# GAT stage of a four-layer graph kernel: node phase dropped, default rows made beside the edge products, and sending scores taken from a second folded matrix on TensorE

### What does this kernel compute?

```python
h = (x @ W.T).reshape(n, h_, d_)
e_src = jnp.einsum('ehd,hd->eh', h[src], a_src)
e_dst = jnp.einsum('ehd,hd->eh', h[dst], a_dst)
e = jax.nn.leaky_relu(e_src + e_dst, NEG_SLOPE)
e = e * (1.0 + et_emb[edge_type]) * edge_weight[:, None]
...
alpha = e / (e_sum[dst] + 1e-10)
out = jnp.zeros((n, h_, d_), x.dtype).at[dst].add(h[src] * alpha[:, :, None]).reshape(n, h_ * d_)
out = out + x
out = (out - mean(out)) / jnp.sqrt(var(out) + LN_EPS) * ln_gamma + ln_beta
...
x = _layernorm(x + out)              # end of layer 2
x = _layernorm(x + _L3_gnn_ref(...)) # layer 3; for a node without an outgoing edge its term is zero
```

### Which lines change?

`node_gat` is gone. Its work is split in three. While the GAT's edge products run, `DefaultRows` loads every node tile, two to a step, and writes to `x3` the row that a node without a receiving edge gets; a row of `x` has mean zero here, so its first norm needs only a variance, which `node_ffn` keeps in `s.var`. `gat_rows` replaces `weighted_sums`: it gathers the key rows, adds them to the divided sums on TensorE, normalises twice and scatters the finished rows over `x3`, at most 40 tiles. `NormedCopy` loads `x3`, normalises and stores to `out` beside the edge products of layer 3. The sending scores come from 12 small products per tile with a second folded matrix, in place of a multiplication, a reduction and an addition on VectorE.

```diff
-def weighted_sums(nc, s, order, name, values, weights, keys, small=0.0):
+def gat_rows(nc, s, order, name, values, weights, keys, table, out, affine, small):
...
+                t2, t7 = t.back(2), t.back(7)
                 if t.exists(ET):
+                    r = t.slot(8)
...
+                    gather(nc, t, order.key_idx, table, xk[:, r, :], gathered[r])
+                if t2.exists(ET):
+                    if t2.m == 0:
+                        pool.wait_ge(params, 32)
+                    pool.wait_ge(gathered[t2.slot(8)], 16 * t2.turn(8) + 16)
+                    if t2.reuses(4):
+                        pool.wait_ge(y2_done, t2.m - 3)
+                    nc.gpsimd.tensor_tensor(xb[:, t2.slot(4), :], xk[:, t2.slot(8), :], shift[:], ALU.add).then_inc(xb_done, 1)
+                if t7.exists(ET):
+                    scatter_rows(nc, pool, t7, order.final_idx, z, z_done, out, scattered, last=N - 1)
...
+                t2, t3, t4, t5, t6 = (t.back(k) for k in (2, 3, 4, 5, 6))
                 if t.exists(ET):
+                    sums.scale(dve, t)
+                    sums.select(dve, t)
+                if t.known() and t.m == 1:
+                    dve.wait_ge(params, 32)
+                if t2.exists(ET):
+                    dve.wait_ge(sums.summed_z, t2.m + 1)
+                    if not (t2.known() and t2.m == ET - 1):
+                        dve.wait_ge(sums.carried_z, t2.m + 1)
+                    nc.vector.tensor_scalar(rz[:, t2.slot(4), H:2 * H], sums.ps_z[t2.slot(2)][:, 0:H], small, None, ALU.add).then_inc(z_added, 1)
+                if t3.exists(ET):
+                    dve.wait_ge(y_done, t3.m + 1)
+                    n1.chunk(dve, t3, ps_y[t3.slot(2)][:])
+                if t2.exists(ET):
+                    dve.wait_ge(z_added, t2.m + 1)
+                    nc.vector.reciprocal(rz[:, t2.slot(4), 0:H], rz[:, t2.slot(4), H:2 * H]).then_inc(rz_done, 1)
+                if t3.exists(ET):
+                    n1.moments(dve, t3)
+                if t2.exists(ET):
+                    r = t2.slot(4)
+                    dve.wait_ge(rz_done, t2.m + 1)
+                    if t2.reuses(2):
+                        dve.wait_ge(y_done, t2.m - 1)
+                    if not (t2.known() and t2.m == ET - 1):
                         for h in range(2):
+                            dve.wait_ge(sums.carried[h], t2.m + 1)
+                    nc.vector.tensor_tensor(
+                        a[:, t2.slot(2), :].rearrange("p (b h d) -> p b h d", b=2, d=DH), sums.sum_heads(t2),
+                        rz[:, r, 0:H].rearrange("p (b h) -> p b h", b=2).unsqueeze(3).to_broadcast([P, 2, H // 2, DH]), ALU.mult).then_inc(a_done, 1)
+                if t3.exists(ET):
+                    dve.wait_ge(n1.stats_done, 2 * t3.m + 2)
+                    nc.vector.scalar_tensor_tensor(centred[:, t3.slot(2), :], ps_y[t3.slot(2)][:], n1.mv[:, t3.slot(4), 0:1], gain[:],
+                                                   ALU.subtract, ALU.mult).then_inc(centred_done, 1)
+                if t4.exists(ET):
+                    n1.invert(dve, t4)
+                if t5.exists(ET):
+                    dve.wait_ge(y2_done, t5.m + 1)
+                    n2.chunk(dve, t5, y2[:, t5.slot(4), :])
+                if t4.exists(ET):
+                    dve.wait_ge(centred_done, t4.m + 1)
+                    dve.wait_ge(n1.scale_done, t4.m + 1)
+                    dve.wait_ge(xb_done, t4.m + 1)
+                    if t4.reuses(4):
+                        dve.wait_ge(z_done, t4.m - 3)
+                    nc.vector.scalar_tensor_tensor(y2[:, t4.slot(4), :], centred[:, t4.slot(2), :], n1.rs[:, t4.slot(4), 0:1],
+                                                   xb[:, t4.slot(4), :], ALU.mult, ALU.add).then_inc(y2_done, 1)
+                if t6.exists(ET):
+                    n2.invert(dve, t6)
+                if t5.exists(ET):
+                    n2.moments(dve, t5)
+                if t6.exists(ET):
+                    n2.shift(dve, t6)
+            tiles(dve, ET, 6, step, U)
...
+                t3, t5, t6 = (t.back(k) for k in (3, 5, 6))
+                if t.exists(ET) and not (t.known() and t.m == 0):
                     sums.carry(act, t)
+                if t6.exists(ET):
+                    b = t6.slot(4)
+                    if t6.reuses(4):
+                        act.wait_ge(scattered[b], 16 * t6.turn(4))
+                    n2.apply(act, t6, z[:, b, :], y2[:, t6.slot(4), :]).then_inc(z_done, 1)
+                if t3.exists(ET):
+                    n1.root(act, t3)
+                if t5.exists(ET):
+                    n2.root(act, t5)
+            tiles(act, ET, 6, step, U)
 
         @f.block.tensor
         def _(pe):
             def step(t):
+                if t.exists(ET):
+                    sums.sums(pe, t, (a_done, lambda n: n), (a_done, lambda n: n))
+                t = t.back(2)
+                if t.exists(ET):
+                    pe.wait_ge(a_done, t.m + 1)
+                    pe.wait_ge(gathered[t.slot(8)], 16 * t.turn(8) + 16)
+                    if t.reuses(2):
+                        pe.wait_ge(centred_done, t.m - 1)
+                    add_tiles(pe, s, ps_y[t.slot(2)][:], (xk[:, t.slot(8), :], a[:, t.slot(2), :])).then_inc(y_done, 1)
+            tiles(pe, ET, 2, step, U)
...
+class NormedCopy:
...
+    def move(self, sp):
+        def step(t):
+            if t.exists(NT):
+                b = t.slot(8)
+                if t.reuses(8):
+                    sp.wait_ge(self.stored[b], 16 * t.turn(8))
+                sp.dma_start(self.rows[:, b, :], rows(self.source, t.m)).then_inc(self.loaded[b], 16)
+            t = t.back(7)
+            if t.exists(NT):
+                b = t.slot(8)
+                sp.wait_ge(self.applied, t.m + 1)
+                sp.dma_start(rows(self.out, t.m), self.rows[:, b, :]).then_inc(self.stored[b], 16)
+        tiles(sp, NT, 7, step, 8)
...
+    def moments(self, dve, t):
+        r = t.slot(4)
+        for j, n in enumerate(self.pair(t)):
+            dve.wait_ge(self.loaded[n.slot(8)], 16 * n.turn(8) + 16)
+            self.nc.vector.bn_stats(self.st[:, r, j, :], self.rows[:, n.slot(8), :]).then_inc(self.chunked, 1)
+        for j in range(2):
+            dve.wait_ge(self.chunked, 2 * t.m + 1 + j)
+            dve.sem_inc(self.f.passed_dve, 1)
+            self.nc.vector.bn_aggr(self.mv[:, r, j, :], self.st[:, r, j, :]).then_inc(self.averaged, 1)
...
+class DefaultRows:
...
+        def step(t):
+            if t.exists(NT):
+                b = t.slot(4)
+                if t.reuses(4):
+                    sp.wait_ge(self.combined, t.m - 3)
+                sp.dma_start(self.x[:, b, :], rows(self.source, t.m)).then_inc(self.loaded[b], 16)
+            t = t.back(6)
+            if t.exists(NT):
+                b = t.slot(8)
+                sp.wait_ge(self.applied, t.m + 1)
+                sp.dma_start(rows(self.out, t.m), self.y[:, b, :]).then_inc(self.stored[b], 16)
+        tiles(sp, NT, 6, step, 8)
...
+    def prepare(self, pool, t):
+        a, b = self.pair(t)
+        tt = self.nc.gpsimd.tensor_tensor
+        if t.m == 0:
+            pool.wait_ge(self.params, 32)
+        pool.wait_ge(self.loaded[a.slot(4)], 16 * a.turn(4) + 16)
+        if t.reuses(2):
+            pool.wait_ge(self.combined, 2 * (t.m - 1))
+        tt(self.scaled[:, t.slot(2), :], self.x[:, a.slot(4), :], self.gain[:], ALU.mult).then_inc(self.made, 1)
+        for n in (a, b):
+            pool.wait_ge(self.loaded[n.slot(4)], 16 * n.turn(4) + 16)
+            if n.reuses(8):
+                pool.wait_ge(self.stored[n.slot(8)], 16 * n.turn(8))
+            tt(self.y[:, n.slot(8), :], self.x[:, n.slot(4), :], self.shift[:], ALU.add).then_inc(self.made, 1)
...
+    def own_gain(self, dve, t):
+        n = self.pair(t)[1]
+        dve.wait_ge(self.loaded[n.slot(4)], 16 * n.turn(4) + 16)
+        if t.reuses(1):
+            dve.wait_ge(self.combined, 2 * t.m)
+        self.nc.vector.scalar_tensor_tensor(self.own[:], self.x[:, n.slot(4), :], self.r[:, bass.ds(n.m, 1)], self.gain[:],
+                                            ALU.mult, ALU.mult).then_inc(self.own_done, 1)
+
+    def combine(self, dve, t, j):
+        n = self.pair(t)[j]
+        here = self.y[:, n.slot(8), :]
+        dve.wait_ge(self.made, 3 * t.m + 2 + j)
+        if j == 0:
+            self.nc.vector.scalar_tensor_tensor(here, self.scaled[:, t.slot(2), :], self.r[:, bass.ds(n.m, 1)], here,
+                                                ALU.mult, ALU.add).then_inc(self.combined, 1)
+        else:
+            dve.wait_ge(self.own_done, t.m + 1)
+            self.nc.vector.tensor_tensor(here, self.own[:], here, ALU.add).then_inc(self.combined, 1)
+
+    def chunk(self, dve, t, j):
+        dve.wait_ge(self.combined, 2 * t.m + 1 + j)
+        self.nc.vector.bn_stats(self.st[:, t.slot(4), j, :], self.y[:, self.pair(t)[j].slot(8), :]).then_inc(self.chunked, 1)
...
+    def apply(self, act, t):
```

(69 more changed lines are left out.)

### What did one profiled run look like?

One profiled execution on the slowest core, in us unless ns is written; L12 is line 12 of the kernel. 1 busy time (PEld: TensorE's weight loads), 2 busy tenths in 40 slices (PEclk: granted clock), 3 DMA queues, 4 the chain that ended last, 5 costly groups with the idle time before them and its releaser, 6 DMA issues. The chain is left out here.

```text
span 2618.5 us, 41440 instructions
## 1 busy us (share of the span) xinstructions
PE 2184.1 (83%) x10580; PEld 1697.7 (65%) x10580; DVE 1637.1 (63%) x4478; ACT 1192.1 (46%) x2587; POOL 1209.4 (46%) x1030
## 2 busy tenths in 40 slices
PE   4469949996999996996999949977567589999775
PEld 3347738885888884774777738866222178888664
DVE  8758849996322323553799944459799932222397
ACT  3123338897222222332799933324477732222255
POOL 3545326775454442001788735510799622222075
PEclk8679979998999997998999969988899889999855
DMA  2153347775555554114699743423799831112153
GB/s 92 7 170 125 109 150 229 243 246 199 175 174 175 175 172 139 57 60 147 187 265 267 223 144 115 118 91 136 259 357 368 320 121 56 56 60 61 59 178 142
DMA packets 212729, 420.76 MB, mean 161 GB/s; under 512 B 47100, under 2 KB 48860, under 8 KB 211872
## 3 DMA queue, kind: packets, MB, share of 16 engines
q1 hardware_dynamic: 156960, 275.05, 30.7%
q0 software_dynamic: 55680, 144.72, 19.2%
HBM read 284.28 MB, written 148.32 MB: 165 GB/s over the span
## 5 line engine op out<-in xcount | busy, mean ns | idle before, releaser
L642 POOL DMA_INDIRECT qkv_xo<-x_d,other_idx x80 | 76.2, 952 | 442.9 <-PE qkv_ps_tk L631 414.9
L1370 DVE TENSOR_TENSOR qkv_prod<-qkv_ps_k,qkv_q 128x512 f32<-128x512 f32 x80 | 55.3, 692 | 313.0 <-PE qkv_ps_k L624 313.0
L1867 POOL DMA_INDIRECT ffn_x<-edge_out_d,place x80 | 125.8, 1573 | 238.8 <-DMA ffn_x<-x_d 225.2
L1411 ACT ACTIVATE values<-qkv_ps_v 128x512 f32 (+1 forms) x80 | 47.8, 598 | 392.6 <-PE qkv_ps_v L624 392.6
L1057 PE MATMUL agg_ps_r<-agg_v,agg_sel 128*128 128x256 f32 x320 | 132.6, 556 | 52.1 <-DVE agg_a L1192 27.2
L642 POOL DMA_INDIRECT res_g<-edge_out_d,place x80 | 109.9, 1374 | 142.7 <-DMA res_shift<-in_gat_b 127.2
L1359 DVE TENSOR_TENSOR qkv_x_o_lo<-qkv_ps_to,qkv_x_o_hi 128x512 fp32r<-128x512 f32 x80 | 55.3, 691 | 178.2 <-ACT qkv_x_o_hi L1399 178.2
L1604 PE MATMUL res_ps_y<-res_x,packed 128*128 128x512 f32 x160 | 92.4, 660 | 80.5 <-DMA res_x<-x_d 41.1
L942 ACT ACTIVATE agg_hi<-agg_ps_t 128x512 fp32r<-128x512 f32 x80 | 47.9, 599 | 226.7 <-PE agg_ps_t L631 226.7
L1661 POOL TENSOR_TENSOR sage_y<-sage_x,sage_half 128x512 f32<-128x512 f32 x80 | 103.7, 1296 | 84.8 <-ACT sage_z L696 66.3
L456 POOL DMA_INDIRECT table_d<-pay,slot x80 | 105.8, 1323 | 62.9 <-issue 62.9
(11 more groups left out here) (350 smaller groups left out, 7113.9 us busy)
## 6 DMA issues: line engine op xcount, KB each, us to landing
edge_out_d<-agg_o SPq DMA_DIRECT2D x80, 256.0 KB, 2.0
sage_x<-in_x SPq DMA_DIRECT2D x80, 256.0 KB, 3.2
x_d<-sage_z SPq DMA_DIRECT2D x80, 256.0 KB
qkv_nodes<-x_d SPq DMA_DIRECT2D x80, 256.0 KB, 2.9
xb_d<-qkv_nodes SPq DMA_DIRECT2D x80, 256.0 KB, 2.6
ffn_x<-x_d SPq DMA_DIRECT2D x80, 256.0 KB, 4.5
ffn_xb<-xb_d SPq DMA_DIRECT2D x80, 256.0 KB, 3.6
x_d<-ffn_z SPq DMA_DIRECT2D x80, 256.0 KB, 4.2
```

The source lines that it names most:

```text
L642: nc.gpsimd.indirect_dma_start(out=out, out_offset=None, in_=table, in_offset=bass.IndirectOffsetOnAxis(ap=idx[:, t.m:t.m + 1], axis=0)).t ...
L1370: nc.vector.tensor_tensor(prod[:, b, :], ps_k[:], q[:, b, :], ALU.mult).then_inc(k_read, 1)
L1867: nc.gpsimd.indirect_dma_start(out=x[:, r, :], out_offset=None, in_=s.edge_out, in_offset=bass.IndirectOffsetOnAxis(ap=order.place[:, t.m: ...
```

### How fast was the old version?

| what | value |
| --- | --- |
| measured time, median of 3 runs | 2621.41 us (2620.12 to 2621.57) |
| the profiled execution: time, span | 2620.34 us, 2618.5 us |
| PE / DVE / ACT / POOL busy over the span | 2184.1 / 1637.1 / 1192.1 / 1209.4 us |
| GAT sums: first and last division `agg_a` (L1118) | 1760.4 and 1835.0 us |
| GAT node phase: first and last product `res_ps_y` (L1604) | 1850.2 and 2076.9 us |
| layer 3 edge products: first `qkv_ps_q` (L624) | 2108.1 us |

### What did the forecast say?

It took DMA to bound the removed node phase, GpSimd the edge products and VectorE the sums. Terms -250 + 90 + 125 + 16 = -19 us gave 2602 us, range 2550 to 2680.

### What happened to the run time?

New time over old: 1.0457, so slower.

The kernel after the change took 2741.18 us (median of 4 runs, 2739.01 to 2743.43) against 2621.49 us before: slower, at a ratio of 1.0457, 95% interval 1.0439 to 1.0475. The profiled spans are 2741.4 and 2618.5 us, 122.9 us apart.

A forecast was written before the change was run, and what follows sets the result against it.

The forecast's parts named there:

- The node phase removed, -250 us: Node phase between the sums and layer 3: the whole DMA-bound phase goes away, removing some 250 us.
- The edge products, +90 us, bound by GpSimd at 6.6 us per tile: GAT edge products: GpSimd replaces TensorE as bound, 6.6 us per tile against 4.47, about +90 us over 40 tiles and drain.
- waits on loads behind it: GAT edge products: waits on loads come behind GpSimd's bound of 6.6 us per tile; no separate size given.
- TensorE's twelve small passes, about 1.2 us: GAT edge products: twelve more small score passes add about 1.2 us per tile, bringing TensorE to 5.7.
- The sums, +125 us at 4.8 us per tile: GAT sums: VectorE's second norm lengthens tiles to about 4.8 us, with a longer drain, +125 us on about 82.
- The smaller terms, +16 us: Normalised copy hides under layer 3's edge products except an 8 us tail; variance copy and wait in FFN add about 8.
- The strongest way to the other side, 2665 us: New sums: TensorE at 0.50 clock bounds at 6 us or more per tile; with edge-product stalls about 2665; slower overall 0.34.
- The margin of 19 us: Whole kernel: the terms sum to -19 us, so faster, at chance 0.58.

### Why was the prediction wrong?

The prediction named 2602 us (range 2550 to 2680); the kernel took 2741.18. The main cause: what replaced the node phase costs more than the phase did, for the most part through the order of the engines' programs. Removing the phase gave 236.0 us back; the work put beside the edge products added 156.8 us there and the finishing of rows in the sums added 174.7. Of the 120 us lost, 94 lie in that order: with three reorderings and no work left out the kernel took 2646.86 us. The other 26 remain with these reorderings; whether a further one would remove them was not tried.

- **The node phase removed, -250 us.** From the last division to layer 3's first product the time fell from 273.1 to 37.1 us, so 236.0: 14 less than named.
- **The edge products, +90 us, bound by GpSimd at 6.6 us per tile.** This step failed: the stage grew by 156.8 us. It took 8.5 us per tile, and GpSimd did not bound it: it was busy 15.62 of 20 us in one stretch and waited 52.3 of 300 us for loads. What set the pace was a circle of waits through four queues: gathered rows landing, transposes, ScalarE finishing older default rows, the store of them, the next load behind that store, GpSimd's addition, the next gather; 15.25 us for two tiles. The prediction had "waits on loads behind it" but gave them no price. When only GpSimd's order was changed, so that the next gathers go ahead of its wide operations, the kernel fell to 2692.62 us, GpSimd was busy 23.18 of 25 us, and the stage took 282.8 us, +105.6. That is the mechanism that the prediction named, mis-sized by about 15 us, at 7.2 us per tile. Issuing the store later instead gave about 20 us, and the load then waited for a buffer.
- **TensorE's twelve small passes, about 1.2 us.** Near in size: in one tile they took 1.36 us. They were not the bound: without them the median fell by 7 us.
- **The sums, +125 us at 4.8 us per tile.** This step failed too: the sums grew by 174.7 us, at 6.39 us per tile. Adding up VectorE's operations was right about its work (with both waits below out of the way it was busy 142.47 of 150 us at 5.14 us per tile, so 4.9) but not about the pace. Two things were not priced. The statistics of one tile stood ahead of the next division, which put TensorE's products (2.05 us for the four selection products in one tile, 1.10 in another) into VectorE's path. And GpSimd's addition ran beside a wide VectorE operation on two SBUF operands, which then took 1.27 us on average in place of 0.74. Moving the statistics alone gave 13 us, since the operation then met the addition in nearly every tile and took 1.78; moving the addition as well brought it to 0.743 us, the tile to 5.14 and the stage to 200.4 us, which is +125.8. That this meets the +125 so closely is partly luck: the prediction had a shorter tile, added a drain and started from 82 us, where first to last division was 74.6.
- **The smaller terms, +16 us.** Layer 3's edge products took 356.6 us against 356.0, so the normalised copy did hide. The FFN stretch grew by 11.8 us and the rest outside these stages by 15.6: 27 in all. No run took these apart.
- **The strongest way to the other side, 2665 us, with TensorE at the low clock as the bound of the sums.** The direction came, by another way. The granted clock was 0.74 to 0.91 over most of the sums after, so both levels (1.2 and 2.4 GHz) were in use, and TensorE was one link of the waits around the division: of two tiles that follow each other, the one with slow products took 7.9 us, 1.57 of them VectorE's wait for TensorE, and the one with fast products took 5.1 without such a wait. Once the statistics and the addition had moved, VectorE set 5.14 us per tile (23.2 to 24.1 of 25 us busy) with the granted clock at 0.80 to 0.90.

Even with those waits and the collision out of the way the sign would have been missed: -236 + 106 + 126 + 27 is +23, near the 26.5 us that the three reorderings left (2646.86 against 2620.37). The margin of 19 us was smaller than the errors of the terms.

The three gains add: 99 us measured singly, 94 together. Whether more buffers for node rows would lower the edge products further was not tried; with the gathers ahead GpSimd waited only 0.3 of 250 us for loads, so its own work would be the limit.

### What carries over to other kernels?

When work is moved into a stage that another engine bounds, add up each engine's busy time, but also follow each new wait around until it comes back to its own engine: a store and a load in one queue, or a statistic ahead of a division, can tie four engines into one circle that none of them fills. Here exchanging two pieces in one engine's program cut the circle (49 us), while delaying the store in it moved the wait to another place (20 us). And a VectorE instruction whose mean is far above that of its own shape elsewhere may be waiting, though the profile counts it as busy.

### What did the runs show of the hardware?

A VectorE operation with both tensors in SBUF is held while a GpSimd operation on SBUF tensors runs, and the hold is counted as its own duration. In the sums the same operation took 0.743 us with GpSimd's addition out of its way. In the kernel after the change it met the addition in 20 of its tiles and took 0.92 to 2.07 us there, with a median of 1.93, ending each time 0.56 us after the addition. The addition lost nothing (about 1.3 us either way), nor did a VectorE operation that reads one tensor from PSUM (0.73 us while the addition ran), and a gather of GpSimd beside the same operation did not hold it (0.74 us). In the node phase before, a like operation took 0.77 us on average with an addition of 1.28 us on GpSimd in every tile, so that the trace before shows next to nothing of the hold. A short operation is held as well: in the edge products with the gathers ahead, one on two elements per partition took 2.24 us on average and up to 3.9, against 0.16 for one of that shape in layer 3's copy. One such instruction was held through the rest of one GpSimd operation and two more behind it:

```profile
1749.83 1.29 POOL L1376 TENSOR_TENSOR gat_def_scaled<-gat_def_x,gat_def_gain 128x512 f32<-128x512 f32 x1
...
1750.41 3.20 DVE L1436 SCALAR_TENSOR_TENSOR gat_def_shifts<-gat_def_mv,gat_def_rs 128x2 f32<-128x2 f32 x1
...
1751.07 2.52 POOL L1381 TENSOR_TENSOR gat_def_y<-gat_def_x,gat_def_shift 128x512 f32<-128x512 f32 x2
```

The VectorE instruction ends at 1753.61 us, GpSimd's second addition at 1753.59.

The Trainium skill, on the page "SBUF — State Buffer", section "SBUF: two separate sides", states that VectorE with two SBUF inputs and a GpSimd operation that reads SBUF take one pair of ports exclusively, for the whole instruction of whichever begins first. On the hold, and on the operand from PSUM that escapes it, the runs agree: 0.743 against 1.93 us, and 0.73 either way. The recorded starts do not fit the rule of who begins first, and the measurement decides: in the sums after the change VectorE's operation is recorded from 2043.55 us, behind one that ends at 2043.63, and GpSimd's from 2043.78, and VectorE was the one held. When each of them first reached for its tensors no run here shows.

The order of GpSimd's program decided where its additions fell in VectorE's. With the statistics behind the division, and GpSimd's scatter, gather and addition in that order, the addition held the same VectorE operation in 31 of 37 tiles; with the addition ahead of the gather it ran beside others that it did not hold, and held that operation in one. That exchange alone was worth 37 us.
